# A mixture-of-experts stage with its second products three slots behind the first

**Profiler page.** The page is one execution under the profiler, slowest core; times in us unless marked ns, Lnnn a source line. Parts: engine busy times, 40 slices in busy tenths (PEclk is TensorE's granted clock), DMA queues, the critical chain, the costliest instruction groups (busy, mean ns, idle before and its releaser), DMA issues.

```text
span 653.7 us, 14829 instructions
## 1 busy us (share of the span) xinstructions
PE 624.1 (95%) x5285; PEld 505.0 (77%) x5285; DVE 460.0 (70%) x1511; ACT 385.5 (59%) x815; POOL 177.0 (27%) x304
## 2 busy tenths in 40 slices
PE   8899999999999999999999999999999998989894
PEld 5688887778888876888887688888875677888772
DVE  5978766768776677787767687876778753666534
ACT  6766655667655567755656776655645213666643
POOL 5121011123101012311011231011226663666650
PEclk9999999999999999999999999999999998999999
DMA  7579991149990013999001210000019212222215
GB/s 154 119 148 165 167 130 30 37 106 171 167 165 13 2 33 89 13 4 4 1 3 34 59 40 1 3 1 1 2 54 346 67 46 66 74 74 75 70 53 177
DMA packets 102696, 48.42 MB, mean 74 GB/s; under 512 B 45008, under 2 KB 95344, under 8 KB 102624
## 3 DMA queue, kind: packets, MB, share of 16 engines
q1 hardware_dynamic: 99264, 42.13, 44.8%
q0 software_dynamic: 2528, 5.22, 2.4%
q10 hardware_dynamic: 832, 0.14, 0.1%
HBM read 14.71 MB, written 24.36 MB: 60 GB/s over the span
## 4 chain that ended last, share of the span: by engine, by line
PE 81%; DVE 6%; ACT 5%; issue 3%; DMA 2%; POOL 1%; DVEq 0%; another core or an unknown queue 0%; POOLq 0%; SPq 0%; ACTq 0%
PE ps_o L1428 19%; PE ps_t L1290 18%; PE ps_s L1394 11%; PE ps_s L1396 10%; PE ps_s L1596 5%; PE ps_s L1495 3%; PE ps_o L1290 2%; PE ps_o L1440 2%; PE ps_o L1585 2%; PE ps_s L1301 2%; PE ps_s L1298 2%; PE ps_t L1509 2%; DVE q_hl L881 1%; ACT k_h L672 1%; DVE w_now L1233 1%
## 5 line engine op out<-in xcount | busy, mean ns | idle before, releaser
L1290 PE MATMUL ps_t<-ident,probs 128*128 128x128 f32 x1104 | 172.8, 273 | 4.4 <-ACT probsT L739 2.0
L1290 PEld LDWEIGHTS ps_t<-ident,probs 128*128 128x128 f32 x1104 | 135.8, 140 | 43.7 <-issue 8.1
L728 ACT ACTIVATE probs<-probs,nmax 128x128 f32<-128x128 f32 (+15 forms) x128 | 153.4, 1199 | 22.9 <-DVE nmax L1063 15.9
L1086 DVE COPY probsT<-ps_t 128x512 f32<-128x512 f32 (+3 forms) x160 | 91.2, 570 | 98.8 <-PE ps_t L1290 97.4
L739 ACT ACTIVATE probsT<-ps_t 128x512 f32<-128x512 f32 (+3 forms) x160 | 89.4, 559 | 97.0 <-PE ps_t L1290 95.8
L1394 PE MATMUL ps_s<-k_h,q_hl 128*128 128x512 f32 (+3 forms) x320 | 141.3, 445 | 0.4 <-DVE q_hl L881 0.4
L1428 PE MATMUL ps_o<-probsT,v_sb 128*64 128x128 f32 x2176 | 140.0, 277 | 0.0
L581 POOL TENSOR_TENSOR rden<-rsum,minus_one 128x2 f32<-128x2 f32 x64 | 44.5, 695 | 346.1 <-ACT probs L728 333.4
L1058 DVE TENSOR_SCALAR_CACHE_REDUCE probs<-ps_s 128x512 f32<-128x512 f32 x192 | 127.8, 686 | 0.3 <-issue 0.3
L1428 PEld LDWEIGHTS ps_o<-probsT,v_sb 128*64 128x64 f32 x2176 | 116.8, 137 | 14.3 <-issue 12.0
L1396 PE MATMUL ps_s<-k_l,q_hl 128*128 128x512 f32 (+3 forms) x320 | 116.8, 366 | 0.0
(11 more groups left out here) (196 smaller groups left out, 742.6 us busy)
## 6 DMA issues: line engine op xcount, KB each, us to landing
x_sorted<-zeros SPq DMA_DIRECT2D x68, 258.0 KB, 8.7
k_h<-k_h SPq DMA_DIRECT2D x32, 128.0 KB, 2.3
k_l<-k_l SPq DMA_DIRECT2D x32, 128.0 KB, 2.3
w_all<-in_L_ffn_W SPq DMA_DIRECT2D x2, 2048.0 KB
xg<-x_sorted SPq DMA_DIRECT2D x47, 65.0 KB
act_s<-y_rows SPq DMA_DIRECT2D x3, 512.0 KB, 6.1
x_acc<-in_L_attn_tokens SPq DMA_DIRECT2D x4, 256.0 KB, 4.4
out<-x_acc SPq DMA_DIRECT2D x3, 256.0 KB, 2.3
```

The source lines that it names most:

```text
L728: nc.scalar.activation(probs[s % 2][h][:, 0:w], probs[s % 2][h][:, 0:w], ACT.Exp, bias=nmax[:, row], scale=-1.0, accum_out=rsum[:, row]).t ...
L1086: nc.vector.tensor_copy(probsT[s % 2][h][:, c * BT:c * BT + w // P, :].rearrange("p n i -> p (n i)"), ps_t[1][:, 0:w]).then_inc(moved1, 1)
L1290: return nc.tensor.transpose(dst, src, ident[:, :])
```

**Starting point.**

| | before |
|---|---|
| time, median of 3 runs | 637.64 us (637.5 to 637.99) |
| span of the profiled execution | 653.7 us |
| TensorE busy | 624.1 us, 95% of the span |
| VectorE busy | 460.0 us, 70% |
| ScalarE busy | 385.5 us, 59% |
| GpSimd busy | 177.0 us, 27% |
| granted TensorE clock, mean | 0.996 of full speed |

**Computes.**

```python
B, T, D = (2, 128, 128)
E = 16
H = 256
K = 2
...
logits = xf @ Wg
_, topi = jax.lax.top_k(logits, K)
mask = jnp.zeros((n, E), bool).at[jnp.arange(n)[:, None], topi].set(True)
gates = jax.nn.softmax(jnp.where(mask, logits, -jnp.inf), axis=-1)
y = jnp.zeros_like(xf)
for e in range(E):
    h = jax.nn.silu(xf @ W1[e] + b1[e]) * (xf @ W11[e] + b11[e])
    y = y + (h @ W2[e] + b2[e]) * gates[:, e, None]
z = jax.nn.silu(xf @ Ws1 + bs1) * (xf @ Ws11 + bs11) @ Ws2 + bs2
return (y + z).reshape(b, t, d)
```

**Change tried.**

- The second product of slot n stands behind the first products of slot n + 3 in TensorE's order (`BEHIND`). ScalarE's copies of it follow in the same order.
- The first products of a slot, both halves, go to one PSUM bank and are announced once; the four banks take turns. The second products take turns in three banks.
- From slot 4 on, four slots are transposed one behind the other into one bank, and ScalarE copies the four in one instruction. The first turns are slot 0, slot 1, and slots 2 and 3.
- Buffers: rows 16 (6 before), weights 6 (3), results 6 (4), `hid` 4 (2). VectorE copies weights two slots ahead (one before).
- GpSimd no longer copies gate and row number of each slot to `row_all`; ScalarE and the scatter read them from `xg`, whose buffer comes free once the slot's scatter has landed.
- Some weights and the mask of the attention move into the memory that the expert stage reuses, which makes room. At the end, the fifth piece of the shared sum waits for the result of slot 44.

```diff
-    XB = 6
-    WB = 3
-    YB = 4
+    XB = 16
+    WB = 6
+    YB = 6
+    HIDS = 4
+    DOWNS = 3
+    AHEAD = 2
+    BEHIND = 3
+    IDS_AT = 5
...
+        TURNS = [(0,), (1,), (2, 3)] + [tuple(range(n, min(n + 4, SLOTS))) for n in range(4, SLOTS, 4)]
+        turn_of = {n: g for g, slots in enumerate(TURNS) for n in slots}
+        TURNS_BEHIND = {n: [g for g, slots in enumerate(TURNS) if g >= 4 and slots[0] == n + 4] for n in range(SLOTS)}
+        TURNS_BEHIND[0], TURNS_BEHIND[2] = [1, 2], [3]
+
+        def turn_bank(g):
+            return ps_t[1] if g == 1 else ps_t[0]
+
+        def slot_columns(g):
+            return slice(TURNS[g][0] % 4 * P, (TURNS[g][-1] % 4 + 1) * P)
+
+        def down_out(n):
+            return (ps_o[0], ps_o[1], ps_t[1])[n % DOWNS][:, 0:D]
...
                 if n >= XB:
-
-                    sp.wait_ge(xgT_psum, n - XB + 1)
-                    sp.wait_ge(row_noted, n - XB + 1)
+                    sp.wait_ge(y_out[(n - XB) % YB], 16 * ((n - XB) // YB + 1))
...
-            def note_row(n):
-
-                pool.wait_ge(xg_in[n % XB], 16 * (n // XB + 1))
-                nc.gpsimd.tensor_copy(row_all[:, n, :], xg[:, n % XB, D:D + 2].bitcast(u32)).then_inc(row_noted, 1)
-
-            for n in range(4):
-                note_row(n)
             for n in range(SLOTS):
-                if n + 4 < SLOTS:
-                    note_row(n + 4)
-                pool.wait_ge(row_noted, n + 1)
                 pool.wait_ge(y_ready, n + 1)
                 nc.gpsimd.indirect_dma_start(
-                    out=y_rows, out_offset=bass.IndirectOffsetOnAxis(ap=row_all[:, n, 1:2], axis=0),
+                    out=y_rows, out_offset=bass.IndirectOffsetOnAxis(ap=xg[:, n % XB, D + 1:D + 2].bitcast(u32), axis=0),
...
-            def x_turned(n):
-                act.wait_ge(xgT_psum, n + 1)
-                nc.scalar.activation(xgT[:, n % 2, :], ps_t[n % 2][:, 0:P], ACT.Copy).then_inc(xgT_ready, 1)
+            def x_turned(g):
+                cols = slot_columns(g)
+                act.wait_ge(xgT_psum, g + 1)
+                nc.scalar.activation(xgT[:, TURNS[g][0] // 4 % 2, cols], turn_bank(g)[:, cols], ACT.Copy).then_inc(xgT_ready, 1)
...
                 act.wait_ge(w_ready, n + 1)
-                act.wait_ge(up_e, n * 2 + 1)
+                if n >= 2:
+
+                    act.wait_ge(hid_e, n - 1)
+                act.wait_ge(up_e, n + 1)
...
-                if n == 0:
-                    x_turned(1)
-                if n + 2 < SLOTS:
-                    x_turned(n + 2)
-                if n >= 1:
-                    y_out_of_psum(n - 1)
-            y_out_of_psum(SLOTS - 1)
+                for g in TURNS_BEHIND[n]:
+                    x_turned(g)
+                if n >= BEHIND:
+                    y_out_of_psum(n - BEHIND)
+            for n in range(SLOTS - BEHIND, SLOTS):
+                y_out_of_psum(n)
...
-                if 1 <= n < SLOTS - 1:
-                    weights_of(n + 1)
-                dve.wait_ge(up_e, n * 2 + 2)
-                if n >= 2:
-
-                    dve.wait_ge(down_e, n - 1)
+                if n + AHEAD < SLOTS:
+                    weights_of(n + AHEAD)
+                dve.wait_ge(sil_e, (n + 1) * HB)
+                if n >= HIDS:
+
+                    dve.wait_ge(down_e, n - HIDS + 1)
...
+            def expert_up(n):
+                pe.wait_ge(xgT_ready, turn_of[n] + 1)
                 pe.wait_ge(w_ready, n + 1)
                 for a in range(2):
                     for m in range(HB):
-                        mm = nc.tensor.matmul(ps_s[2 * b + a][:, m * P:(m + 1) * P],
-                                              w_now[:, n % WB, a * H + m * P:a * H + (m + 1) * P], xgT[:, b, :],
-                                              start=True, stop=True)
-                    mm.then_inc(up_e, 1)
-                if n == 0:
-                    turn_in(1)
-                if n + 2 < SLOTS:
-                    turn_in(n + 2)
-                if n >= 1:
-                    expert_down(n - 1)
-            expert_down(SLOTS - 1)
+                        at = a * H + m * P
+                        mm = nc.tensor.matmul(ps_s[n % RING][:, at:at + P], w_now[:, n % WB, at:at + P],
+                                              xgT[:, n // 4 % 2, n % 4 * P:(n % 4 + 1) * P], start=True, stop=True)
+                mm.then_inc(up_e, 1)
...
+            turn_in(0)
+            for n in range(SLOTS):
+                expert_up(n)
+                for g in TURNS_BEHIND[n]:
+                    turn_in(g)
+                if n >= BEHIND:
+                    expert_down(n - BEHIND)
+            for n in range(SLOTS - BEHIND, SLOTS):
+                expert_down(n)
...
             for i in range(len(PIECES)):
+                if i == LAST:
+                    pe.wait_ge(y_ready, SLOTS - 2)
                 add_up(i, shared, True, False)
```

More of the change, by code:

```diff
@@ L196, in attention_moe_layer @@
         ws_down = sb("ws_down", [P, SB, D], f32)
[L197 to L200, removed]
         wgate_sb = sb("wgate_sb", [P, HEADS], f32)
@@ L206, in attention_moe_layer @@
         empty_row = sb("empty_row", [P, SORTED // P], i32)
-        mask = sb("mask", [P, BANK], f32)
         stat = sb("stat", [P, 4, NT], f32)
@@ L261, in attention_moe_layer @@
         minus_one = sb("minus_one", [P, 2], f32, attn)
+        wq_sb = sb("wq_sb", [P, HEADS, DH], f32, attn)
+        wk_sb = sb("wk_sb", [P, HEADS, DH], f32, attn)
+        wv_sb = sb("wv_sb", [P, HEADS * DH], f32, attn)
+        wo_sb = sb("wo_sb", [P, PAIRS, D], f32, attn)
+        mask = sb("mask", [P, BANK], f32, attn)
         attn.close()
@@ L296, in attention_moe_layer @@
         xg = sb("xg", [P, XB, D + 2], f32, moe)
-        row_all = sb("row_all", [P, SLOT_TILES, 2], u32, moe)
-        xgT = sb("xgT", [P, 2, P], f32, moe)
+        xgT = sb("xgT", [P, 2, 4 * P], f32, moe)
         sil = sb("sil", [P, 2, H], f32, moe)
-        hid = sb("hid", [P, 2, H], f32, moe)
+        hid = sb("hid", [P, HIDS, H], f32, moe)
         y_sb = sb("y_sb", [P, YB, D], f32, moe)
@@ L374, in attention_moe_layer @@
         route_consts, b2_summed = sem("route_consts"), sem("b2_summed")
-        row_noted = sem("row_noted")
         yg_in = [sem(f"yg_in{i}") for i in range(len(PIECES))]
@@ L474, in _ @@
             for n in range(SLOTS):
-                if n % IDS == XB - 1 and n // IDS + 1 < SLOT_TILES // IDS:
+                if n % IDS == IDS_AT and n // IDS + 1 < SLOT_TILES // IDS:
                     load_rows(n // IDS + 1)
                 if n >= XB:
-                    sp.wait_ge(xgT_psum, n - XB + 1)
-                    sp.wait_ge(row_noted, n - XB + 1)
+                    sp.wait_ge(y_out[(n - XB) % YB], 16 * ((n - XB) // YB + 1))
                 at = first_rows[n // IDS % 2][n % IDS]
@@ L818, in y_out_of_psum @@
                     act.wait_ge(y_out[n % YB], 16 * (n // YB))
-                act.wait_ge(row_noted, n + 1)
                 act.wait_ge(down_e, n + 1)
-                nc.scalar.activation(y_sb[:, n % YB, :], ps_o[n % 2][:, 0:D], ACT.Copy,
-                                     scale=row_all[:, n, 0:1].bitcast(f32)).then_inc(y_ready, 1)
+                nc.scalar.activation(y_sb[:, n % YB, :], down_out(n), ACT.Copy,
+                                     scale=xg[:, n % XB, D:D + 1]).then_inc(y_ready, 1)
             x_turned(0)
             for n in range(SLOTS):
-                b = n % 2
                 act.wait_ge(w_ready, n + 1)
-                act.wait_ge(up_e, n * 2 + 1)
+                if n >= 2:
+                    act.wait_ge(hid_e, n - 1)
+                act.wait_ge(up_e, n + 1)
                 for m in range(HB):
                     cols = slice(m * P, (m + 1) * P)
-                    nc.scalar.activation(sil[:, b, cols], ps_s[2 * b][:, cols], ACT.Silu,
+                    nc.scalar.activation(sil[:, n % 2, cols], ps_s[n % RING][:, cols], ACT.Silu,
                                          bias=w_now[:, n % WB, UP + m:UP + m + 1]).then_inc(sil_e, 1)
-                if n == 0:
-                    x_turned(1)
-                if n + 2 < SLOTS:
-                    x_turned(n + 2)
-                if n >= 1:
-                    y_out_of_psum(n - 1)
-            y_out_of_psum(SLOTS - 1)
+                for g in TURNS_BEHIND[n]:
[4 more added lines that the diff above has]
+                y_out_of_psum(n)
             act.preload_act_table(ACT.Sqrt)
@@ L1242, in _ @@
             for n in range(SLOTS):
-                b = n % 2
-                if 1 <= n < SLOTS - 1:
-                    weights_of(n + 1)
-                dve.wait_ge(up_e, n * 2 + 2)
-                if n >= 2:
-                    dve.wait_ge(down_e, n - 1)
+                if n + AHEAD < SLOTS:
[3 more added lines that the diff above has]
+                    dve.wait_ge(down_e, n - HIDS + 1)
                 for m in range(HB):
-                    dve.wait_ge(sil_e, n * HB + (m + 1))
```

(28 more changed lines are left out.)

**Predicted.** With the waits gone, TensorE would bound the expert stage at 1.45 us a slot: 16.3 us gained, less about 1.2 us at the end and 2.1 us for filling and reloads, gives 637.6 - 13.0 = 624.6 us, between 621.5 and 629.5.

**Effect.** New time over old: 1.0016, so close to no change.

| | before | after |
|---|---|---|
| time, median | 637.59 us (637.02 to 638.41, 20 runs) | 638.75 us (637.27 to 640.51, 20 runs) |
| ratio to before | | 1.0016, 95% interval 1.0010 to 1.0022 |
| span of the profiled execution | 653.7 us | 636.9 us |

By the medians the change made the kernel slower by 1.16 us; by the ratio of the runs it is 0.16%. The forecast was 13.0 us faster.

What follows compares the result with a forecast made beforehand.

Steps and rivals of the forecast that it cites:

- The waits that the forecast wanted to remove: Expert stage: second products free a weight buffer, VectorE copies the next weights, TensorE starts; 16.3 us to gain.
- The step that failed: Expert stage, slot 0 to slot 46: 83.0 us, 1.81 us a slot, of which TensorE needs 66.7 us.
- too few weight buffers: Expert stage: three weight buffers hold TensorE; six, with earlier copies and later second products, take the 16.3 us loop off the path.
- the end: After the stage, last second products come faster than GpSimd scatters: one more scatter left over, about 1.2 us given back.
- filling and reloads: Expert stage: filling a pipeline of depth three and VectorE's reloads of expert numbers cost about 2.1 us, an estimate.
- a floor of 66.7 us: Expert stage: TensorE's twelve weight loads and matmuls and one transpose a slot, 46 x 1.45 us.
- The rival in the forecast: Expert stage: scatters slow to 1.85 us a slot beside busier VectorE and pace it, 641 us; slower given 0.03.

**Why the prediction was wrong.**

**The main cause.** The forecast was 13 us faster; the kernel became 1.16 us slower (638.75 against 637.59 us, ratio 1.0016). The waits that the forecast wanted to remove, 16.3 us in the first trace of the kernel before, are not in its ordinary executions. Recorded again, the unchanged kernel had a span of 635.9 us and not 653.7, and needed 1.49 us from slot to slot and not 1.81; TensorE's own pace is 1.45. There were 1.8 us to gain in the stage, 46 x 0.04, and not 16. The change shortened the stage by 2.3 us, started the last scatter of results no earlier for it, and lost 0.9 us behind that scatter.

**The step that failed** is the first one: to price the stage, at 1.81 us a slot with 16.3 us of waits to remove, by a trace whose execution was not one of those that the time is made of. The page and the times said so beside each other: the first trace's span of 653.7 us stood against runs of 637.0 to 638.4 us, while in the other traces the span is 1.7 us or so below its own execution's time. A span above every timed run is a record of another course of events, and a wait in it is a price only if a second record has it too.

**The reading of those waits failed too.** The forecast began them with the weight buffers: second products free one of three, VectorE copies the next weights, TensorE starts. VectorE's rows for `hid`, from 542 to 612 us of each record of the kernel before (busy us, mean ns, idle us before and what ended it), put something ahead of that; first the first record, then the second:

```profile
L1253 DVE SCALAR_TENSOR_TENSOR hid<-ps_s,w_now,sil 128x128 f32<-128x128 f32 x72 | 21.9, 346 | 24.3 <-PE ps_s L1596 18.6 <-ACT sil L831 3.8 <-issue 1.7
L1253 DVE SCALAR_TENSOR_TENSOR hid<-ps_s,w_now,sil 128x128 f32<-128x128 f32 x92 | 28.0, 347 | 13.5 <-ACT sil L831 13.5
```

In the first record `hid` waited 18.6 us for TensorE's first products, 3.4 us of it once at the stage's start and the rest in waits of at most 1.6 us; in the second record it never waited for them. The second products came late as well; the chain of the first record (start us, us, what) has one that took 1.85 us until it released a copy of weights, where it has 0.45 us for most others:

```profile
557.93 0.45 PE ps_o L1585 x4
...
559.38 1.85 PE ps_o L1585 x4
561.26 0.06 DVEq L1233
561.36 0.57 DVE w_now L1233
561.93 0.14 issue
562.07 1.13 PE ps_s L1596 x8
```

So in that execution TensorE's products reached the other engines late about once in three slots, and the late copy of weights was a later link of the chain. What made them late is not known, and no run shows whether six weight buffers would have shortened such an execution. A stage that starts late behind an idle TensorE, as in the first trace, was tried, and it was not that: with slot 0's rows read twice ahead of the stage, the unchanged kernel took 641.1 us, at 1.49 us a slot.

**Right in kind: too few weight buffers, in ordinary executions.** There a slot waits for its weights only where VectorE stops for 0.66 us to load eight expert numbers: then a slot takes 1.6 to 1.75 us instead of 1.45, five times in the stage. With six weight buffers and copies two slots ahead, and nothing else of the change but the moves in memory that make room, these waits were gone: the stage took 66.9 us instead of 68.6 and the kernel 636.05 us, ratio 0.9972 (0.9961 to 0.9983). The Trainium skill, "Perfetto Trace Analysis", section "Identifying Performance Opportunities", says that the same gap repeating on the engine that should be saturated can mean too few buffers. For these gaps this case agrees, with the 1.7 us just given.

**Undersized: the end.** The forecast left 1.2 us there, one scatter more than before. From the last first products to the last scatter it is 4.0 us in the unchanged kernel (611.16 to 615.17) and 6.3 us in the changed one (608.92 to 615.25): 2.3 us more. With a lag of three slots, four second products are left behind the last first products, and not two. Their results become ready within 1.6 us, and GpSimd takes 1.26 us for each scatter. So the last scatter starts at the same time as before, though TensorE's last first products start 2.2 us earlier. With a lag of two slots the last scatter starts 5.1 us behind the last first products, and the kernel took 637.28 us, ratio 0.9991 (0.9982 to 1.0001). With a lag of one it is 4.0 us, but the second products then wait for `hid`, the stage took 71.3 us and the kernel 640.21 us.

**Oversized: filling and reloads.** The forecast allowed 2.1 us for filling the deeper pipeline and for VectorE's reloads. The stage came to 66.3 us against a floor of 66.7 us in the forecast, but that floor counts 46 second products at 0.45 us, and with a lag of three slots three of them stand behind the last first products. Without these the floor is 65.4 us (an estimate), so that some 0.9 us of the allowance was spent.

**The rival in the forecast** did not come: scatters that slow to 1.85 us a slot and pace the stage would have made it 641 us. The stage ran at 66.3 / 46 = 1.44 us a slot.

**Not foreseen: the clock at the end.** From the start of the last scatter to the last instruction it is 635.9 - 615.17 = 20.7 us in the second record of the unchanged kernel and 636.9 - 615.25 = 21.6 us in the changed one. Ahead of the sums over the scattered results, TensorE makes some products that nothing uses (warm-up), and then idles until the first results are read back. The windows of the changed kernel (us, busy us of PE, PEld, DVE, ACT, POOL; granted clock, DMA share, GB/s):

```profile
618.16:621.15 2.99, 0.00 (x0) 0.00 (x0) 0.00 (x0) 0.00 (x0) 0.00 (x0) 1.00 0.74 208
621.15:624.50 3.35, 3.35 (x6) 2.19 (x7) 0.91 (x5) 0.20 (x1) 0.00 (x0) 0.50 1.00 381
```

and of the unchanged one, recorded again:

```profile
619.77:621.14 1.37, 0.01 (x1) 0.00 (x0) 0.00 (x0) 0.00 (x0) 0.00 (x0) 1.00 0.92 299
621.14:624.50 3.36, 3.12 (x9) 1.36 (x9) 1.28 (x8) 0.74 (x3) 0.00 (x0) 1.00 0.97 376
```

After 2.99 us without work the first 3.35 us of sums ran at 0.50, the 1.2 GHz level; after 1.37 us they ran at 1.00, 2.4 GHz. The idle stretch is longer because TensorE ran ahead: its warm-up products end 1.6 us earlier (618.16 against 619.77), and the results arrive no earlier. From the start of the sums over results to the last ones it is 7.8 us against 6.9. Other records have the same pair: the changed kernel, started late by a second read of slot 0's rows, idled 3.00 us there and had 0.52 over the next 3.36 us; with a lag of two slots, or with more weight buffers and earlier copies alone, the stretches without work were at most 1.5 us and the clock stayed at 1.00 over the sums. The Trainium skill, "TensorE: Matmul & The Clock Gate", Part 1, puts it so: "the default state is throttled, and activity releases the throttle"; the rows of these records agree.

**The sum, from the two profiles of ordinary executions:** stage 66.3 - 68.6 = -2.3 us; last scatter +2.3 us; behind it +0.9 us. Together +0.9 to +1.0 us, as the spans have it (636.9 - 635.9), and 1.16 us by the medians of the timed runs. Of the 2.3 us in the stage, buffers alone give 1.7 us; two second products, 0.45 us each, only moved from the stage to the end, where the second term has them. A lag of two slots instead of three takes back 1.24 us of the second term and 0.8 of the 0.9 us behind the last scatter (20.9 us), and puts one second product, 0.45 us, back into the stage. The clock's share goes by these records and was not tried by itself.

**What to carry to other kernels.**

Hold a profile's span against the timed runs before pricing a wait from it: where the span is longer than every timed run, record the kernel again, and count only the waits that both records have. Where one engine already works almost without a gap, letting it run further ahead gains little, and what it leaves behind drains at the pace of the slower engine: a lag of three slots left four results, at 1.26 us each. Of a change in several parts, the part that fits the wait can be worth more alone than the whole: here more weight buffers and earlier copies gained 1.8 us, the whole lost 1.16 us.

**What the hardware showed beside this.**

Of two recorded executions of the same unchanged program, one was some 18 us longer in span (653.7 against 635.9 us), 14.5 us of it in the expert stage; no timed run showed such a length. In the stage of that execution VectorE waited 18.6 us for TensorE's first products, in the other not at all. At the end of the changed kernel, scatters of one tile of 128 rows each follow one another on GpSimd at 1.26 us (613.99 to 615.25), though the last result was ready at 612.60.
